# Expert results scattered into one output array, with a wait for the forerunner by the plan, and no final sum

## What was changed

The second array, its zeroing and the final sum are gone: every scatter goes to `out`. A scatter still waits for the scatter before the last. Besides, tiles 1 and 2 wait until their forerunner has landed, and every tile from the third on reads from a table in SBUF up to where it has to wait for the semaphore of its forerunner: if its block is the next one behind the forerunner's (so of the same expert), the number is 16 lower, which the scatter before that has already reached. VectorE computes this table from the plan in two parts of three short operations, for tiles 1 to 31 behind the first results and for the others when the second part of the plan is there. A small constant is loaded for it at the start.

```diff
--- before.py
+++ after.py
@@ -40,9 +40,6 @@
 PLAN_STEP = EARLY_B + 2
 STATIC = 2 * RING
 PADROWS = 128
-ACCS = 2
-STAGES = 4
-SB = B // STAGES
 
 
 def adaln_attn_moe(nc: bass.Bass, a, out):
@@ -59,7 +56,6 @@
             return ctx.enter_context(nc.semaphore(name))
 
 
-        more_rows = nc.dram_tensor("more_rows", [ROWS + PADROWS, H], F32, kind="Internal").ap()
         x_sorted = nc.dram_tensor("x_sorted", [TCOLS * 128, XW], F32, kind="Internal").ap()
         x_tiles = x_sorted.rearrange("(t p) w -> t p w", p=128)
 
@@ -139,6 +135,7 @@
         be = sb("be", [128, E * BE])
         zrow = xb
         scratch = sb("scratch", [128, 1])
+        all_landed = sb("all_landed", [1, NT])
 
         cnt = sb("cnt", [128, E], I32)
         ntile = sb("ntile", [128, E], I32)
@@ -156,6 +153,9 @@
         plan = BT[0][0:1, 0:2 * PLAN_COLS + E].bitcast(I32)
         plan_rows = plan[:, 0:2 * PLAN_COLS].rearrange("o (w t) -> o w t", w=2)
         first_pad = plan[:, 2 * PLAN_COLS:2 * PLAN_COLS + E]
+        own_row = BT[1][0:1]
+        landed = own_row[:, 0:NT].bitcast(I32)
+        hop_row = own_row[:, PLAN_COLS:PLAN_COLS + NT]
         rspread = hT[:].rearrange("p c t -> p (c t)")
         zeros = hT[:].rearrange("p c t -> p (c t)").bitcast(BF16)
 
@@ -173,8 +173,6 @@
         hh = halves(W2[0])
         sg = halves(PT[0])
         yb = halves(WqT) + halves(WoT)
-        stage = [We[:, i * 2 * SB * H:(i + 1) * 2 * SB * H].rearrange("p (a b h) -> p a b h", a=2, b=SB) for i in range(STAGES)]
-
 
         bank = [ps(f"bank{i}") for i in range(8)]
         SC = bank[0:4]
@@ -213,10 +211,9 @@
         s_first_pad = sem("first_pad_rows_known")
         s_pads = sem("pad_rows_behind_experts_stored")
         s_loaded = [sem(f"tile_loaded{i}") for i in range(RING)]
-        s_added = [sem(f"rows_added{i}") for i in range(ACCS)]
-        s_sum_in = [sem(f"sums_loaded{i}") for i in range(STAGES)]
-        s_sum_done = sem("sums_done")
-        s_sum_out = sem("sums_stored")
+        s_added = [sem(f"rows_added{i}") for i in range(2)]
+        s_landed = sem("landings_to_wait_for_known")
+        s_hops = sem("row_block_steps_known")
         names = ("xgT_ready xgT_done gu_ready gub_done gclip_done uclip_done sig_done glu_done "
                  "hh_done hhT_ready hhT_done y_ready yb_done").split()
         f = {n: sem(n) for n in names}
@@ -319,13 +316,12 @@
             sp.dma_start(biases[:], a["biases"].partition_broadcast(128)).then_inc(s_qv, 16)
             early(1, 1, 0)
             sp.dma_start(WoT[:], a["WoT"]).then_inc(s_rest, 16)
+            sp.dma_start(all_landed[:], a["all_landed"]).then_inc(s_rest, 16)
             late(0, 0, 0)
 
             sp.dma_start(x_tiles[TCOLS - 1], a["pad_tile"]).then_inc(s_tinit, 16)
             sp.wait_ge(s_init, 2)
             sp.dma_start(out[ROWS:ROWS + PADROWS], zrow[:]).then_inc(s_pad, 16)
-            sp.dma_start(more_rows.rearrange("(b p) h -> p b h", p=128),
-                         zrow[:].unsqueeze(1).broadcast_to([128, (ROWS + PADROWS) // 128, H])).then_inc(s_pad, 16)
 
             def load(k):
                 v = planned(mybir.EngineType.SP, 1, k, 0, RING, TCOLS - 1)
@@ -377,16 +373,8 @@
                 load(j + EARLY // RING)
             load(NT // RING)
 
-            by_stage = [r[0:ROWS].rearrange("(n b p) h -> n p b h", b=SB, p=128) for r in (out, more_rows)]
             sp.wait_ge(s_added[0], 16 * ((NT + 1) // 2))
             sp.wait_ge(s_added[1], 16 * (NT // 2))
-            for n in range(STAGES):
-                for w in range(ACCS):
-                    sp.dma_start(stage[n][:, w], by_stage[w][n]).then_inc(s_sum_in[n], 16)
-            for n in range(STAGES):
-                sp.wait_ge(s_sum_done, n + 1)
-                sp.dma_start(by_stage[0][n], stage[n][:, 0]).then_inc(s_sum_out, 16)
-            sp.wait_ge(s_sum_out, 16 * STAGES)
 
 
         @block.gpsimd
@@ -398,7 +386,7 @@
             def residual(b, par, half):
                 wait(pool, s_late[par], (half + 1) * 48)
                 if isinstance(b, int) and b == 0:
-                    pool.wait_ge(s_pad, 32)
+                    pool.wait_ge(s_pad, 16)
                 wait(pool, z["x1_done"], b)
                 pool.tensor_tensor(out=xb[:], in0=xrow[par][:], in1=bo[:], op=ALU.add).then_inc(z["xb_done"], 1)
 
@@ -434,14 +422,21 @@
 
             for par in range(2):
                 pool.wait_ge(s_x1_stored[par], 16 * (B // 2))
-            pool.wait_ge(s_pad, 32)
+            pool.wait_ge(s_pad, 16)
 
             def add(t):
 
-                stand_alone(pool, (f["yb_done"], t + 1), (s_added[t % ACCS], t // ACCS * 16))
+                if t in (3, EARLY):
+                    pool.wait_ge(s_landed, 1 if t == 3 else 2)
+                stand_alone(pool, (f["yb_done"], t + 1), (s_added[t % 2], t // 2 * 16))
+                if t in (1, 2):
+                    stand_alone(pool, (s_added[(t - 1) % 2], 16))
+                if t > 2:
+                    need = pool.value_load(landed[0:1, t:t + 1], min_val=16, max_val=16 * NT)
+                    stand_alone(pool, (s_added[(t - 1) % 2], need))
                 pool.indirect_dma_start(
-                    out=(out, more_rows)[t % ACCS], out_offset=bass.IndirectOffsetOnAxis(ap=xg[t % RING][:, H:H + 1].bitcast(I32), axis=0),
-                    in_=yb[t % 4][:], in_offset=None, compute_op=ALU.add).then_inc(s_added[t % ACCS], 16)
+                    out=out, out_offset=bass.IndirectOffsetOnAxis(ap=xg[t % RING][:, H:H + 1].bitcast(I32), axis=0),
+                    in_=yb[t % 4][:], in_offset=None, compute_op=ALU.add).then_inc(s_added[t % 2], 16)
 
             for t in range(SCATTER_AT):
                 add(t)
@@ -672,7 +667,7 @@
                     if isinstance(i, int) and i == -1:
                         keep_busy(3, zeros[:, 0:128], zeros)
                 if isinstance(i, int) and i == 1:
-                    pe.wait_ge(s_rest, 16)
+                    pe.wait_ge(s_rest, 32)
                 if tail:
                     t_wo(i - 1)
                 if attn:
@@ -1150,6 +1145,23 @@
                 so_far()
                 then(dve.scalar_tensor_tensor(out=t_r[:], in0=t_s[:], scalar=tile_id[:, 0:1], in1=early_left[:, 0:1],
                                               op0=ALU.add, op1=ALU.add))
+
+            h = [0]
+
+            def landings(lo, hi):
+
+                c = PLAN_AT
+                rows = plan_rows[:, 1]
+                dve.wait_ge(s_plan, PLAN2 if lo else PLAN1)
+                dve.tensor_tensor(out=hop_row[:, lo:hi], in0=rows[:, c + lo:c + hi], in1=rows[:, c + lo - 1:c + hi - 1],
+                                  op=ALU.subtract).then_inc(s_hops, 1)
+                dve.wait_ge(s_hops, h[0] + 1)
+                dve.tensor_scalar(out=hop_row[:, lo:hi], in0=hop_row[:, lo:hi], scalar1=1.0, scalar2=-16.0,
+                                  op0=ALU.is_equal, op1=ALU.mult).then_inc(s_hops, 1)
+                dve.wait_ge(s_hops, h[0] + 2)
+                dve.tensor_tensor(out=landed[:, lo:hi], in0=hop_row[:, lo:hi], in1=all_landed[:, lo:hi], op=ALU.add)\
+                    .then_inc(s_landed, 1)
+                h[0] += 2
 
             def plan_step(i):
                 return isinstance(i, int) and i == PLAN_STEP
@@ -1251,6 +1263,7 @@
             uclip(3, 1)
             glu(3, 1, 3, e(3))
             y_out(1, 1, 0, 1, e(1))
+            landings(0, EARLY)
             choose(B - 1)
 
             def tstep(t, u, k, expert):
@@ -1281,6 +1294,8 @@
                     then(dve.tensor_copy(plan_rows[:, :, PLAN_AT + EARLY:PLAN_AT + EARLY + LATE_COLS],
                                          YB[u % 2][0:1, H:H + 2 * LATE_COLS].rearrange("o (w t) -> o w t", w=2)))
                     assert n[0] == PLAN2
+                if t == ROW_AT + 3:
+                    landings(EARLY, NT)
                 tstep(t, u, t // RING, lambda back, u=u: e(u - back))
                 if t == RANK_AT + 3:
                     place_slots(B - 1, 1)
@@ -1300,10 +1315,6 @@
                     late_tile()
                     in_range()
             tile_steps(dve, mybir.EngineType.DVE, STATIC // RING, (NT - 1) // RING, NT + 2, tstep)
-
-            for n in range(STAGES):
-                dve.wait_ge(s_sum_in[n], 16 * ACCS)
-                dve.tensor_tensor(out=stage[n][:, 0], in0=stage[n][:, 0], in1=stage[n][:, 1], op=ALU.add).then_inc(s_sum_done, 1)
 
 
 LATE_COLS = NT - EARLY
@@ -1374,6 +1385,7 @@
             p[:, None].astype(np.float32) + S * np.arange(B, dtype=np.float32)], -1),
         "patterns": np.concatenate([np.tile(mask, (1, GH)), q < k, np.ones((128, 128))], -1).astype(bf),
         "pad_tile": pad_tile,
+        "all_landed": ((np.arange(NT, dtype=np.float32) + 1) // 2 * 16).reshape(1, NT),
     }
     nc = bacc.Bacc("TRN2", target_bir_lowering=False, num_devices=1)
     feeds, aps = {}, {}
```

## What the kernel has to compute

```python
def reference(x, adapter_idx, expert_idx, ...):      # x: 16 x 128 x 256 f32
    x = x + attn(cond(x, W, A[adapter_idx], Bm[adapter_idx], scalings), Wq, ..., Wo, bo)   # 16 heads, causal
    h = cond2(x, W2[expert_idx], b2[expert_idx])
    # ffn over the 2048 tokens of h:
    logits = h @ router_weight.T + router_bias                   # 16 experts
    top_val, top_idx = top_k(logits, 4);  top_val = softmax(top_val)
    router_scores = zeros_like(logits).at[arange(T)[:, None], top_idx].set(top_val)
    gate, up = split(einsum('th,ehd->etd', h, gate_up_proj) + gate_up_proj_bias)    # D = 256
    gate = minimum(gate, 7); up = clip(up, -7, 7)
    glu = gate * sigmoid(gate * 1.702)
    y = einsum('etd,edh->eth', (up + 1) * glu, down_proj) + down_proj_bias
    return x + (y * router_scores.T[:, :, None]).sum(0)
```

## Where the time went without the edit

| | before |
|---|---|
| median of 3 runs | 573.34 us (570.86 to 573.74) |
| the profiled execution, its own time | 573.35 us |
| span in the profile | 571.5 us |
| busy: PE, DVE, ACT, POOL | 91%, 73%, 44%, 46% |
| expert stage in steady run, 368 to 541 us: PE busy | 172.0 of 173 us |
| 541 to 550.2 us: PE, DVE, POOL busy | 2.5, 1.8, 4.7 us |
| 550.2 to 571.5 us: PE, DVE, POOL busy | 0, 4.9, 0 us; DMA engines 89% |

### One profiled run, no edit

One profiled execution on the slowest core, in us unless ns is written; L12 is line 12 of the kernel. 1 busy time (PEld: TensorE's weight loads), 2 busy tenths in 40 slices (PEclk: granted clock), 3 DMA queues, 4 the chain that ended last, 5 costly groups with the idle time before them and its releaser, 6 DMA issues. The chain is left out here.

```text
span 571.5 us, 11594 instructions
## 1 busy us (share of the span) xinstructions
PE 522.5 (91%) x2774; PEld 339.7 (59%) x2776; DVE 415.2 (73%) x1139; ACT 253.7 (44%) x820; POOL 261.3 (46%) x196
## 2 busy tenths in 40 slices
PE   9999999999999999998988979799999999999900
PEld 4666666776666776665554546466666666666500
DVE  0668877777877777788776858678888888788812
ACT  2665565666565666554634313233333333333300
POOL 1411555444455544455326455354545555455520
PEclk9999999999999999999999989999999999999965
DMA  6914554344554444554405484745555555555469
GB/s 208 322 75 141 180 170 125 125 152 149 179 179 133 130 134 149 171 169 160 129 29 99 68 199 68 165 63 86 90 94 93 80 93 95 89 84 93 56 160 309
DMA packets 55166, 75.60 MB, mean 132 GB/s; under 512 B 8530, under 2 KB 45906, under 8 KB 54866
## 3 DMA queue, kind: packets, MB, share of 16 engines
q1 hardware_dynamic: 40690, 55.96, 32.9%
q0 software_dynamic: 14448, 19.31, 19.9%
HBM read 49.39 MB, written 28.23 MB: 136 GB/s over the span
## 5 line engine op out<-in xcount | busy, mean ns | idle before, releaser
L601 PE MATMUL bank<-We,xT 128*128 x316 | 149.8, 596 | 0.0
L410 POOL TENSOR_TENSOR kM<-kT,small 128x1024 f32<-128x1024 f32 x32 | 60.0, 1896 | 130.5 <-ACT kT L809 130.5
L796 ACT ACTIVATE P<-P,nmax 128x128 f32<-128x128 f32 x256 | 92.1, 393 | 47.4 <-DVE nmax L927 47.2
L643 PE MATMUL bank<-We,PT 128*128 x316 | 83.6, 388 | 3.0 <-ACT PT L833 2.6
L415 POOL DMA_INDIRECT x_sorted<-x,slot_row x64 | 63.9, 998 | 39.1 <-DVE x L1044 22.2
L601 PEld LDWEIGHTS bank<-We,xT 128*128 128x128 f32 x316 | 54.4, 192 | 37.9 <-issue 37.8
L823 ACT ACTIVATE xT<-bank 128x256 f32<-128x256 f32 x79 | 30.3, 383 | 93.1 <-PE bank L594 93.1
L559 PE MATMUL bank<-kM,qT 128*128 128x512 f32 x128 | 64.9, 612 | 0.0
L643 PEld LDWEIGHTS bank<-We,PT 128*128 128x128 f32 x316 | 54.7, 192 | 9.9 <-issue 5.6
L803 ACT ACTIVATE PT<-bank 128x512 f32<-128x512 f32 x64 | 37.9, 592 | 29.5 <-PE bank L566 28.7
L442 POOL DMA_INDIRECT out_rows<-WqT,kM x20 | 31.9, 1594 | 34.0 <-DVE WqT L1066 29.8
(11 more groups left out here) (144 smaller groups left out, 903.9 us busy)
## 6 DMA issues: line engine op xcount, KB each, us to landing
We<-in_experts SPq DMA_DIRECT2D x16, 768.0 KB, 5.3
kM<-x_sorted SPq DMA_DIRECT2D x70, 136.5 KB, 2.6
be<-in_expert_biases SPq DMA_DIRECT2D x16, 384.0 KB, 6.4
W<-in_W SPq DMA_DIRECT2D x16, 256.0 KB
x_sorted<-in_pad_tile SPq DMA_DIRECT2D x17, 136.5 KB, 3.5
more_rows<-xb SPq DMA_DIRECT2D x1, 2176.0 KB, 9.1
xT<-in_xT SPq DMA_DIRECT2D x16, 128.0 KB
xrow<-in_x SPq DMA_DIRECT2D x16, 128.0 KB
```

Source lines behind the costliest of these rows:

```text
L410: pool.tensor_tensor(out=kM[:, c], in0=kT[:, c, :].unsqueeze(1).broadcast_to([128, CH, S]), in1=kmask[:].unsqueeze(2).broadcast_to([128, C ...
L601: return pe.matmul(GU[par][:], xgT[par][:, c * 128:(c + 1) * 128], We[:, bass.ds(e * WE + c * 2 * D, 2 * D)], start=(c == 0), stop=(c == C ...
L643: m = pe.matmul(YB[par][:, 0:H], hhT[par][:, c * 128:(c + 1) * 128], We[:, bass.ds(e * WE + (C * 2 * D + c * H), H)], start=(c == 0), stop ...
L796: m = act.activation(P[:, g, n, :], P[:, g, n, :], ACT.Exp, bias=nmax[:, g, n:n + 1], accum_out=summed)
```

## Forecast, written ahead of the run

The prediction took PE to set the expert stage's pace, tiles 3 us apart, and summed 573.3 - 21.3 + 12.6 + 4 + 4 = 572.6, less a little for loads that no longer wait: 572 us, range 562 to 583.

## Measured

Run time went up by 2.1%.

The changed kernel takes 584.08 us (582.96 to 585.31, 4 runs), the kernel before 572.17 us in the same comparison: a ratio of 1.0207 with a 95% interval of 1.0168 to 1.0246, so slower by 11.9 us; the whole interval lies above 1, its lower end at 1.7%. The forecast was 572 us with a range of 562 to 583.

What follows compares the result with a forecast made beforehand.

Steps and rivals of the forecast that it cites:

- slack takes the rest: Expert stage: a tile that is no next block but followed by one costs little; next may start 1.9 us later.
- the early tiles: First tiles, expert changes before tile 15: scatters 1 and 2 start later, ring loads up to 4 us later; +4 us.
- the late loss: Part blocks, tiles 32 on: thirteen runs of one to three tiles lose about 8 us, rings absorb half; +4 us.
- the sum: Behind the last scatter's landing at 550.15 us: final sum to 571.5 us, all on the path, removed; -21.3 us.
- A waiting scatter: Where the forerunner wait acts, two scatters stand 4.57 us apart: landing 3.80, then restart.
- The spare tiles at the end: Last tiles: 7 spare, never a next block; seven steps of 4.57 us start the last scatter at 558.9; +12.6 us.
- The strongest way to the other side: Tail landings of 4.1 us and too many one-tile runs for the rings: serial waits cost 30 us, 582 us.

## Afterwards

### Why the prediction was wrong

What made the kernel slower: the wait of a scatter for its forerunner's landing. With the table, its read and the wait instruction that uses it kept, but no such wait binding, and odd tiles in an array of their own, the kernel takes 558.4 us, with the waits 584.1 us: 25.6 us, more than the 18.2 us that the removed sum gives back. With all waits kept and the data spread over two arrays it takes 583.1 us, so it is the order and not the shared array.

The step that failed is that slack and the rings of buffers would take up delays of the scatters. The prediction let a pair of tiles of one expert cost next to nothing ("slack takes the rest"), put the early tiles at 4 us and halved the late loss. Nothing was taken up: the early waits alone cost 9.1 us, the largest error of all terms. Besides, the sum gave back 3.1 us less than forecast, and the table and its read, put at nothing, cost 3.8 us.

1. *The sum is all on the path and worth 21.3 us.* On the path it is, but the size is 18.2 us: with the sum alone removed the kernel takes 554.7 against 572.8 us. The prediction took everything behind the last landing (550.15 to 571.5 us) for the sum. About 3.6 us pass there without it too; the traces end 7.4 us behind the start of the last scatter, of which its landing is 3.8. Error 3.1 us.

2. *A waiting scatter stands 4.57 us behind its forerunner.* Right: 4.57 and 4.63 us at the first two, 4.60 us mean over the last six steps. The Trainium skill, page "DMA: Bandwidth & Descriptors", section "Rules for kernel authors", says why such a wait can't just be dropped: an accumulating DMA reads its destination and writes it later, and another's addition that lands in between is lost. No run here tried that. By the fit in the Trainium skill, same page, section "Anatomy of one DMA", 2.0 us plus bytes over 436 GB/s, a tile of 128 KB would take 2.3 us, an estimate; the trace has 3.8 us from start to landing, and the measurement decides.

3. *The spare tiles at the end cost 12.6 us.* Right in mechanism, and in size within 1 us. There are six spare tiles and not the assumed seven; six steps of 4.57 us in place of the 15.7 us from tile 72 to tile 78 make 11.7 us. Between tile 72 and 78 the changed kernel falls 11.9 us further behind, and with the wait taken from the six spare tiles alone it takes 571.7 us, 12.4 us less. That is the largest single term.

4. *The early tiles cost 4 us.* The way was right, late scatters making late loads, but the size is 9.1 us, which freeing tiles 1 to 31 of the wait gives. The two fixed waits set scatter 2 back by 4.2 us (4.6 forecast), and the steps with a wait behind it brought that to 8.9 us by tile 31. The prediction counted the runs of two and three tiles per expert as all but free. Part of it passes through TensorE: its longest wait for a loaded tile is 5.0 us instead of 3.7, and behind that wait its granted clock is 0.66 instead of 0.92 (340 to 350 us).

5. *The late left blocks lose 8 us, of which the rings of buffers absorb half.* The absorption is wrong, and the 8 us too: the result near 4 us is luck. The 41 left tiles of 16 experts stood mostly in twos and threes and seldom alone, and a pair, one tile with and one without a wait, takes 4.6 + 1.9 = 6.5 us against the 6.04 us of two tiles on TensorE. So each pair adds about 0.4 us, and nothing of it is absorbed: from tile 32 to tile 72 the lag grows by 5.4 us. Freeing tiles 33 to 72 gives 8.0 us in time and 6.9 us at the last scatter of the trace, 1.6 us of it early lag made up. The rings don't help because their buffers come free on the landing of a scatter. So the chain's delay is handed on to TensorE, which was 121.8 us busy in the 126 us from 415 to 541 us (125.2 before) and ended 15.4 us later than before.

6. *The table and the register read cost nothing.* The prediction left them out of the sum. The kernel that has them without a binding wait is 3.8 us above the one without sum, table and read (558.4 against 554.7 us; intervals of the ratios overlap, traces agree). This part is measured as a whole; which of its parts costs how much stays open. The traces show that the last result is written 2.6 us later (547.02 against 544.42 us) and the last scatter follows it 1.2 us later than without them. It isn't the same everywhere: with the table and read in place and tiles 1 to 31 free of the wait, scatter 31 is only 1.4 us later than before.

From the kernel before to the changed one, step by step: -18.2 + 3.8 + 25.6 = 11.2 us, against 11.9 measured. That they add up is no check, since each step is the difference of neighbouring medians; the 0.7 us are the two medians of the kernel before, 572.83 and 572.17 us. The three shares of the waits, 9.1, 8.0 and 12.4 us, sum to 29.5 and not to 25.6, in part because with the late stretch freed the scatters there also make up 1.6 us of the early lag; the rest isn't told apart from the 1.5 us between comparisons. The strongest way to the other side, named in the prediction, was 30 us of serial waits and 582 us; that is nearly what came, but not for its reasons: landings were 3.8 us and not 4.1, and the runs were mostly of two tiles and not of one. The range missed by 1 us at its top. The errors of the four terms (early tiles 5.1 us, table 3.8, sum 3.1, late tiles 1.4 by the lag in the trace) all pointed one way.

### What to carry to other kernels

When a change makes transfers wait for each other's landing, compare start-to-start with the wait (here 4.6 us) against the pace of the engine that feeds them, over the real pattern of waiting and free steps; if the mean step is longer, the transfers are the new last chain. A ring of buffers that come free only when such a transfer has landed absorbed none of it here, and handed the delay on to TensorE. Price what a final phase saves from the start of the last step that stays, in a run without that phase, and not from the gap in the trace, since the kernel's end costs something by itself. Here the cheapest repair is shown too: padding work that touches no real row needs no order, and freeing six spare tiles brought 12.4 us back, to 571.7 us, level with the kernel before (0.9977, interval up to 1.0001). In that run the spare tiles were named by number for these inputs, and the odd ones went to the pad rows of a second array; one array for all of them wasn't tried.

### What the runs showed of the hardware

- An accumulating scatter of 128 rows of 1 KB lands 3.8 us after its start by the median when scatters wait for each other, whether all go to one array (3.7 to 6.2 us) or alternate between two (3.6 to 6.6 us), and the next can start 0.8 us after the landing. In the kernel before, where two are often in flight, the median is 4.1 us.
- Two scatters without a wait between them start 1.86 us apart with the register read in the stream (426.41 and 428.27 us), in this pair not slower than the 1.93 us without it (301.77 and 303.70 us).
- Some 3.6 us pass between the last landing and the end of the span, in the changed kernel and in the one without the sum alike.
